# Moving x1 with its statistics and gate, and one low part, within VectorE's attention step

## The diff under test

Four moves within a step, with no work added or removed. On VectorE x1 and its gate term go from the start of the step to behind the first piece of the normalization, the statistics behind the second low part, the aggregate ahead of the second maxima, and the logits lg behind the mask. The low part of the third chunk group goes from behind the third maxima to right behind the second. On ScalarE, zr goes from ahead of the third group of exponentials to behind it.

```diff
@@ ScalarE @@
-                    if l == 0 and t.exists(NT):
-                        act.wait_ge(lg_d, t.done(T0))
-                        act.wait_ge(rs2, t.done(T0))
-                        wait(act, ra_d, t.done(RA0[l], RA[l], less=2 * RA[l]))
-                        f(zr[:, t.slot(2), :], lg[:, t.slot(2), :], ACT.Exp,
-                          scale=rstd[:, 1, t.slot(2):t.slot(2) + 1]).then_inc(z_d, 1)
                     t = s.at(-4)
...
                     exps(2)
                     t = s.at(-3)
+                    if l == 0 and t.exists(NT):
+                        act.wait_ge(lg_d, t.done(T0))
+                        act.wait_ge(rs2, t.done(T0))
+                        wait(act, ra_d, t.done(RA0[l], RA[l], less=2 * RA[l]))
+                        f(zr[:, t.slot(2), :], lg[:, t.slot(2), :], ACT.Exp,
+                          scale=rstd[:, 1, t.slot(2):t.slot(2) + 1]).then_inc(z_d, 1)
@@ VectorE @@
                     in_y = t.exists(NT)
-                    if in_y:
-                        dve.wait_ge(pv_d, t.done(T0))
...
-                        v.scalar_tensor_tensor(out=x1[:, t.slot(2), :], in0=YB[:, 0:D], scalar=scale,
...
-                        v.scalar_tensor_tensor(out=from_xy[:, t.slot(2), :], in0=YB[:, D:DG], scalar=scale,
...
                         v.reciprocal(rinv[:, r.slot(2), :], esum[:, r.slot(2), :]).then_inc(rc_d, 1)
-                    if in_y:
-                        dve.wait_ge(yc_d, t.done(T0))
-                        v.bn_stats(bst[:, 1, t.slot(2), :], x1[:, t.slot(2), :]).then_inc(st2, 1)
                     if s.c >= 0:
                         first_norm(s.at(1))
                     if in_a and l == 0:
                         after_a(1)
                         v.reciprocal(sig, den).then_inc(ra_d, 1)
-                    if in_y:
-                        gate(dve, "dve", st2, t.done(T0))
-                        wait(dve, sh2, t.done(T0, less=2))
-                        v.bn_aggr(mv[:, 1, t.slot(2), :], bst[:, 1, t.slot(2), :]).then_inc(ag2, 1)
                     if in_a and l == 0:
                         after_a(2)
                         v.tensor_tensor(biased, sig, eb[:], ALU.add).then_inc(ra_d, 1)
-                    if in_y:
...
-                        v.scalar_tensor_tensor(out=lg[:, t.slot(2), :], in0=gc[:, l, l, :], scalar=mv[:, 1, t.slot(2), 0:1],
...
                     if r.exists(NT):
                         normalize(0)
+                    if in_y:
+                        dve.wait_ge(pv_d, t.done(T0))
...
+                        v.scalar_tensor_tensor(out=x1[:, t.slot(2), :], in0=YB[:, 0:D], scalar=scale,
...
+                        v.scalar_tensor_tensor(out=from_xy[:, t.slot(2), :], in0=YB[:, D:DG], scalar=scale,
...
                     probs_low(1)
+                    if in_y:
+                        dve.wait_ge(yc_d, t.done(T0))
+                        v.bn_stats(bst[:, 1, t.slot(2), :], x1[:, t.slot(2), :]).then_inc(st2, 1)
...
+                    if in_y:
+                        gate(dve, "dve", st2, t.done(T0))
+                        wait(dve, sh2, t.done(T0, less=2))
+                        v.bn_aggr(mv[:, 1, t.slot(2), :], bst[:, 1, t.slot(2), :]).then_inc(ag2, 1)
                     n = s.at(2)
                     negmax(1)
+                    probs_low(2)
                     if r.exists(NT):
                         normalize(1)
                     if in_a:
                         after_a(TOP[l] + 4)
                         v.tensor_tensor(mask, oh[:, qa, 0, :], oh[:, qa, 1, :], ALU.add).then_inc(ra_d, 1)
+                    if in_y:
+                        dve.wait_ge(ag2, t.done(T0))
+                        dve.wait_ge(zy_d, t.done(T0))
+                        if l == 0:
+                            wait(dve, z_d, t.done(T0, less=2))
+                        v.scalar_tensor_tensor(out=lg[:, t.slot(2), :], in0=gc[:, l, l, :], scalar=mv[:, 1, t.slot(2), 0:1],
...
-                    probs_low(2)
                     if r.exists(NT):
                         normalize(2)
```

More of the change, by code:

```diff
@@ L1084, in attention @@
                     in_y = t.exists(NT)
-                    if in_y:
-                        dve.wait_ge(pv_d, t.done(T0))
-                        dve.wait_ge(xb_d, t.done(T0))
-                        wait(dve, x1_st[t.slot(2)], t.at(-2).dmas(2, R0))
-                        wait(dve, xn2_d, t.done(T0, less=2))
-                        v.scalar_tensor_tensor(out=x1[:, t.slot(2), :], in0=YB[:, 0:D], scalar=scale,
-                                               in1=xr[:, t.slot(2), :], op0=ALU.mult, op1=ALU.add).then_inc(yc_d, 1)
-                        dve.wait_ge(zx_d, t.done(T0))
-                        v.scalar_tensor_tensor(out=from_xy[:, t.slot(2), :], in0=YB[:, D:DG], scalar=scale,
-                                               in1=from_x[:, t.slot(4), :], op0=ALU.mult, op1=ALU.add).then_inc(zy_d, 1)
                     if in_a and l == 0:
@@ L1126, in attention @@
                         v.tensor_tensor(biased, sig, eb[:], ALU.add).then_inc(ra_d, 1)
-                    if in_y:
[L1128 to L1131, removed]
-                        v.scalar_tensor_tensor(out=lg[:, t.slot(2), :], in0=gc[:, l, l, :], scalar=mv[:, 1, t.slot(2), 0:1],
-                                               in1=from_xy[:, t.slot(2), :], op0=ALU.mult,
-                                               op1=ALU.subtract if l == 0 else ALU.add).then_inc(lg_d, 1)
                     if in_a:
@@ L1160, in attention @@
                         normalize(0)
+                    if in_y:
+                        dve.wait_ge(pv_d, t.done(T0))
+                        dve.wait_ge(xb_d, t.done(T0))
+                        wait(dve, x1_st[t.slot(2)], t.at(-2).dmas(2, R0))
+                        wait(dve, xn2_d, t.done(T0, less=2))
+                        v.scalar_tensor_tensor(out=x1[:, t.slot(2), :], in0=YB[:, 0:D], scalar=scale,
+                                               in1=xr[:, t.slot(2), :], op0=ALU.mult, op1=ALU.add).then_inc(yc_d, 1)
+                        dve.wait_ge(zx_d, t.done(T0))
+                        v.scalar_tensor_tensor(out=from_xy[:, t.slot(2), :], in0=YB[:, D:DG], scalar=scale,
+                                               in1=from_x[:, t.slot(4), :], op0=ALU.mult, op1=ALU.add).then_inc(zy_d, 1)
                     if in_b:
@@ L1192, in attention @@
                         v.tensor_tensor(mask, oh[:, qa, 0, :], oh[:, qa, 1, :], ALU.add).then_inc(ra_d, 1)
+                    if in_y:
[4 more added lines that the diff above has]
+                        v.scalar_tensor_tensor(out=lg[:, t.slot(2), :], in0=gc[:, l, l, :], scalar=mv[:, 1, t.slot(2), 0:1],
+                                               in1=from_xy[:, t.slot(2), :], op0=ALU.mult,
+                                               op1=ALU.subtract if l == 0 else ALU.add).then_inc(lg_d, 1)
                     if s.exists(NT):
```

## The program it belongs to

```python
x = x + tanh(g_xattn[0]) * xattn0(layernorm(x), ctx)
x = x + tanh(g_ffn[0])   * moe0(layernorm(x))   # gate: sigmoid(x @ gate_w.T), top 2 of score + expert_bias
x = x + tanh(g_xattn[1]) * xattn1(layernorm(x), ctx)
x = x + tanh(g_ffn[1])   * moe1(layernorm(x))   # gate: x @ wg, top 2, softmax over the two

def xattn(x, ctx):
    q, k, v = x @ Wq, ctx @ Wk, ctx @ Wv        # split in 16 heads
    return softmax(q @ k.T * 0.125) @ v @ Wo + bo
```

## Where the time went without the edit

| | |
|---|---|
| time, median of 3 runs | 1352.2 us (1351.21 to 1354.3) |
| profiled execution: time, span | 1351.28 us, 1349.6 us |
| busy: TensorE, VectorE, ScalarE, GpSimd | 92%, 77%, 63%, 49% of the span |
| busy of the 100 us from 200 us (layer 0): TensorE, VectorE, ScalarE | 96.53, 96.10, 81.93 us |
| busy of the 100 us from 780 us (layer 1): TensorE, VectorE, ScalarE | 93.37, 91.72, 79.15 us |
| start of rinv to start of the next, layer 0 and layer 1, most steps | 9.04 us, 9.38 us |
| VectorE idle ahead of x1 until YB is done, most steps, layer 0 and layer 1 | 0.31 us, 0.74 us |
| the same gap in the first steps, layer 0 and layer 1 | 1.43 and 0.87 us; 1.24, 0.95 and 0.87 us |
| start to start in layer 0: x1, its gate term, its statistics, their aggregate | 0.40, 0.13, 0.29, 0.12 us |

### Its profile

How to read it: one execution, slowest core, us unless ns; L and a number is a source line. 1 busy time by engine, 2 the same in 40 slices (tenths; PEclk the granted TensorE clock), 3 DMA queues, 4 the chain that set the end, 5 groups by cost and what they waited for, 6 DMA issues and landing times.

```text
span 1349.6 us, 35180 instructions
## 1 busy us (share of the span) xinstructions
PE 1236.7 (92%) x8236; PEld 1124.5 (83%) x8237; DVE 1036.0 (77%) x3925; ACT 852.2 (63%) x3115; POOL 665.7 (49%) x970
## 2 busy tenths in 40 slices
PE   8989999999857999999999899999997479999997
PEld 6979888888756999999998788888887469999996
DVE  4669999999997666666666689999999956666664
ACT  3558888888853666666664678777787434444442
POOL 2323666666753344444461245656557724444444
PEclk9989999999988999999998899999999689999999
DMA  7001222224444444444440112212154324544444
GB/s 202 14 12 44 81 73 68 81 80 130 155 149 135 68 76 78 72 78 72 74 89 9 32 51 74 79 62 80 60 167 152 119 58 77 81 75 79 76 74 52
DMA packets 98213, 110.95 MB, mean 82 GB/s; under 512 B 11824, under 2 KB 88880, under 8 KB 98096
## 3 DMA queue, kind: packets, MB, share of 16 engines
q1 hardware_dynamic: 71504, 73.68, 18.2%
q0 software_dynamic: 26592, 35.93, 15.9%
HBM read 62.05 MB, written 47.51 MB: 81 GB/s over the span
## 4 chain that ended last, share of the span: by engine, by line
PE 52%; DVE 31%; issue 9%; ACT 3%; DMA 2%; SPq 1%; POOL 1%; POOLq 1%; DVEq 0%; PEldq 0%; PEld 0%; ACTq 0%
PE SC L533 8%; PE SC L535 8%; PE SC L534 8%; DVE PTl L1047 7%; PE PT L762 5%; DVE EX L1105 4%; DVE nmx L1057 3%; PE YB L533 2%; PE MB L535 2%; PE MB L533 2%; PE MB L534 2%; PE SC L636 2%; ACT EX L867 2%; PE YB L535 2%; PE YB L534 2%
## 5 line engine op out<-in xcount | busy, mean ns | idle before, releaser
L867 ACT ACTIVATE EX<-SC,nmx 128x77 f32<-128x77 f32 x1024 | 318.8, 345 | 38.2 <-DVE nmx L1057 38.2
L867 ACT ACTIVATION_READ_ACCUMULATOR EX<-SC,nmx 128x1 f32 x1024 | 232.7, 227 | 0.0
L533 PE MATMUL YB<-VW,PTh 128*128 128x264 f32 x640 | 197.4, 308 | 33.9 <-DVE PTl L1047 33.9
L534 PE MATMUL YB<-VW,PTh 128*128 128x264 f32 x640 | 185.5, 290 | 0.0
L535 PE MATMUL YB<-VW,PTl 128*128 128x264 f32 x640 | 184.9, 289 | 0.0
L1553 POOL DMA_INDIRECT out<-yt,spot x71 | 110.1, 1550 | 151.4 <-DMA out<-yt,spot 83.3
L1553 POOL DMA_INDIRECT x_between<-yt,spot x71 | 109.7, 1544 | 150.9 <-DMA x_between<-yt,spot 112.4
L1508 POOL DMA_INDIRECT expert_rows_in<-xn,slot x128 | 136.6, 1067 | 64.1 <-issue 44.6
L533 PEld LDWEIGHTS YB<-VW,PTh 128*128 128x128 f32 x640 | 124.2, 194 | 46.3 <-DVE PTl L1047 46.2
L855 ACT ACTIVATE PTh<-PT 128x512 fp32r<-128x512 f32 (+1 forms) x192 | 103.2, 544 | 84.1 <-PE PT L654 84.1
L533 PE MATMUL SC<-A,xTh 128*128 128x462 f32 (+1 forms) x384 | 143.7, 374 | 2.6 <-DVE xTl L1180 2.1
(11 more groups left out here) (307 smaller groups left out, 3633.2 us busy)
## 6 DMA issues: line engine op xcount, KB each, us to landing
xgt<-expert_rows_in SPq DMA_DIRECT2D x142, 132.0 KB
Wraw<-in_up SPq DMA_DIRECT2D x16, 512.0 KB, 4.4
Wraw<-in_dn SPq DMA_DIRECT2D x16, 512.0 KB, 5.4
xin<-in_x SPq DMA_DIRECT2D x32, 128.0 KB, 2.2
xr<-in_x SPq DMA_DIRECT2D x32, 128.0 KB, 2.5
x_between<-x SPq DMA_DIRECT2D x32, 128.0 KB, 2.9
xin<-x_between SPq DMA_DIRECT2D x32, 128.0 KB, 2.1
xr<-x_between SPq DMA_DIRECT2D x32, 128.0 KB, 2.5
```

What stands on the lines that cost most here:

```text
L533: mm(ps, hi_w, hi_m, start=first, stop=False)
L534: mm(ps, hi_w, lo_m, start=False, stop=False)
L867: m = f(EX[:, q, h * NKEY:(h + 1) * NKEY], SC[g][:, k:k + NKEY], ACT.Exp, bias=nmx[:, q, h:h + 1], accum_out=esum[:, q, h:h + 1])
```

## Expected

VectorE was taken to bound the steps between fill and drain; +5.5 us in layer 0, -3.6 and -1.6 in layer 1, about 1.5 back and about 1 lost at the ends summed to about zero: 1352 us, range 1342 to 1359.

## Measured

Change in run time: -0.36%.

The changed kernel took 1348.62 us (median of 20 runs, 1345.74 to 1353.92) beside 1353.32 us for the kernel before (20 runs): ratio 0.9964, interval 0.9954 to 0.9974.

The account below looks back on a forecast made before the run.

Parts of the forecast that it names:

- The gap ahead of x1 goes: VectorE's wait for YB ahead of x1, 0.31 us in layer 0 and 0.74 us in layer 1, would be removed.
- TensorE's slack: Between fill and drain, TensorE was said to have slack while VectorE bounds the step; no size given.
- A loop closes through the second maxima: Maxima, exponentials, start of VectorE's next step, maxima would set the step: 9.29 us in layer 0, 9.23 us in layer 1.
- Layer 1's stretch: VectorE in layer 1, rinv to the end of the second maxima: 5.50 us, less 0.64, plus 0.95.
- Layer 0 loses 5.5 us in its middle steps: Layer 0's loop of 9.29 us would be 0.25 us slower for some 22 steps, +5.5 us.
- Layer 1 gains 3.6 us, and 1.6 us from three long masks: Layer 1: 0.15 us faster for 24 steps, -3.6 us; three steps with a 0.7 us mask lose their surplus, -1.6.
- The first steps give 1.5 us back: The first steps, with gaps near 1 us, would gain about 1.5 us.
- The drain and the steps with weights cost 1 us: The drain and the steps with weights would together lose about 1 us.
- the sum: All gains and losses over the kernel together: about zero.
- The two end terms: First steps giving about 1.5 us back, and drain and steps with weights costing about 1 us.
- The strongest way to a slower end: Layer 0 loses 5.5 us, layer 1's loop closes as late as YB's wait did: near 1357 us; slower 0.31.
- zr decide layer 0: If zr does not hold den, the loop stays open and part of both gaps goes: 1343 us for half.

## Looking back

### Why the prediction was nearly right, and where its sum failed

The main cause of the outcome: the change replaces one ring of waits by another, and in layer 1 it also takes a stretched instruction out of VectorE's step. Before, VectorE had to wait for YB at the start of its step (0.31 us in layer 0, 0.74 us in layer 1). After, x1 and its gate term, about 0.53 us, stand between rinv and the second maxima, and the step is second maxima, ten exponentials, start of VectorE's next step, second maxima. That this ring sets the step was shown with one extra instruction of 0.33 us: behind the maxima it left the steps at 9.23 and 9.15 us, ahead of them it made them 9.56 and 9.47 us, and VectorE's only waits are those for ScalarE. The middle steps went from 9.04 to 9.23 us in layer 0 and from 9.38 to 9.15 us in layer 1.

Most of layer 1's gain is not the difference of the two rings. In the kernel before, 16 of its 23 middle steps took 9.37 to 9.40 us, and in them VectorE's one-hot instruction oh lasted 0.34 to 0.35 us instead of 0.16, beside GpSimd's addition of the bias. In two more oh lasted 0.65 to 0.67 us (9.71 and 9.67 us), in three the mask lasted 0.70 to 0.75 us instead of 0.15 (9.75 to 9.78 us), and in the two where neither was stretched the step took 9.19 and 9.20 us, with the same wait of 0.74 us for YB. Compared with 23 steps of 9.19 to 9.20 us, the stretched instructions make 5.7 of the 6.9 us that layer 1's middle steps gained; the rings alone, 9.19 to 9.20 against 9.15 us, make about 1.2. In the changed kernel the addition comes later and neither instruction is stretched. This is read from the kernel's own steps; no run moved the addition alone.

Step by step:

- The gap ahead of x1 goes: right, but moving x1 without the early low part loses time. The low part moved alone removed the gap in layer 0 (8.6 to 8.8 us a step). Moving x1 with its gate term, statistics and aggregate while the low part stayed also removed the gap, yet made the kernel 3.6% slower, because TensorE then waits 1.41 us for the low part and the first low part of the next step waits for TensorE's turn-over. The prediction named this part but gave it no time of its own. TensorE's slack, which it took for granted, was small in layer 0: busy for 96.53 us of 100, beside VectorE's 96.10.
- A loop closes through the second maxima: right in mechanism. Its length was forecast as 9.29 us in layer 0 and 9.23 us in layer 1; it came out at 9.23 and 9.14. ScalarE's part was met (3.42 forecast, 3.41 measured; 3.38 and 3.39). VectorE's stretch up to the maxima was sized 0.08 and 0.10 us too long: 5.87 against 5.79, 5.81 against 5.71. Most of that is the first norm, whose successor started 0.31 us behind it before and 0.25 to 0.27 us after, and the maxima, 0.62 and 0.60 us.
- Layer 1's stretch came out near in part by luck. Its 5.50 us from rinv to the maxima's end were read in one of the three steps with a long mask, in which oh lasted 0.16 us. In a step with oh at 0.35 us it is 5.67 us (844.95 to 850.62), and the same sum gives a loop of 9.40 us, no gain at all. That the change would move GpSimd's addition away from oh was not foreseen.
- Layer 0 loses 5.5 us in its middle steps: 23 steps lost 4.4 us (207.9 to 212.3 us). The dependent chain that was priced in is there: sig, biased and max start 0.23 and 0.20 us apart.
- Layer 1 gains 3.6 us, and 1.6 us from three long masks: 23 steps gained 6.9 us (217.2 to 210.3 us). The 1.6 us are the masks' own excess, three times 0.55; those three steps were only 0.37 to 0.40 us longer than the most frequent 9.38, as oh was short in them, so by the step lengths the term was 1.1. The surplus over the forecast is the shorter loop.
- The first steps give 1.5 us back: wrong, they cost 0.4 us (32.44 to 32.61 us and 31.90 to 32.11 us up to the fifth rinv). The ring closes there too: rinv waits 0.65 to 0.98 us in the third to fifth steps of layer 1.
- The drain and the steps with weights cost 1 us: wrong. The steps with weights gained 2.0 us (44.65 to 43.43 and 43.87 to 43.07 us), and what lies outside the layers' steps cost 0.9.

So the step that failed is the sum: about zero was forecast, and the terms of the profiled executions add up to 4.4 - 6.9 + 0.4 - 2.0 + 0.9 = -3.2 us (1349.6 to 1346.4). Two loops 0.06 and 0.08 us too long, over some 23 steps each, make about 3 us of the difference. The two end terms, each wrong in sign, nearly cancel, which is luck.

The strongest way to a slower end, layer 1's new wait as late as the old one, didn't come: it ends 0.23 us earlier. Nor does zr decide layer 0: with zr back ahead of the third group of exponentials layer 0 still took 9.14 to 9.19 us a step, waiting for the exponentials instead.

What the change leaves on the table shows in the low part moved by itself: 1341.64 us, ratio 0.9897 (0.9871 to 0.9923). There x1 and its gate term stay out of the ring and layer 0 runs at 8.6 to 8.8 us. In layer 1 that kernel takes 9.43 to 9.50 us in most steps, where the changed one takes 9.15: oh is stretched to 0.66 us or more beside GpSimd's bias addition, while x1's move shifts that addition away from it. The low part alone with that addition at another place was not tried.

Left open: why the first norm's successor starts some 0.05 us earlier, and why the steps with weights became shorter.

### What to carry to other kernels

In a software pipeline an idle gap tells which ring of waits is the longest now, not what its removal is worth: write down the next ring before moving work, with the distance between each result that another engine waits for and the point where that engine's answer is needed. Work moved from behind such a result to ahead of it lengthens that ring, though no engine does more; the extra instruction of 0.33 us did so by its whole duration. To find out which ring holds a step, put one spare instruction behind and ahead of the suspected result: the side that costs nothing is outside the ring. Read the waits beside it, since two rings can share a stretch. And before a step is taken as typical, compare the length of each of its instructions with that of the same instruction in other steps: one that is stretched in most steps looks like work.

### What the hardware showed beyond that

In layer 1 of the kernel with the low part moved alone, VectorE's oh, 16 elements a partition, took 0.66 to 0.68 us instead of 0.16 in 18 of 23 steps. In each of these it started 0.08 to 0.11 us after GpSimd began to add 128x256 values in SBUF (0.73 to 0.74 us), and it ended 0.02 to 0.04 us after that addition did. In three other steps oh started 0.01 to 0.03 us after the addition and kept its 0.16 to 0.17 us; there the addition took 0.77 to 0.80 us. In layer 1 of the kernel before, oh took 0.34 to 0.35 us in most steps, and three masks 0.70 to 0.75 us; one of these masks started 0.51 us into a GpSimd addition of 1.18 us and ended within 0.03 us of it. The third maxima, which read PSUM, took 0.46 us during that addition in layer 0 of the changed kernel, and 0.46 us apart from it in the kernel before. The Trainium skill, "SBUF — State Buffer", section "Who interferes with whom", says that VectorE and GpSimd share one pair of ports under an exclusive lock, and that nothing else contends among the engines; the stretched instructions here agree.

A chain of dependent small VectorE instructions started 0.20 to 0.23 us apart (sig, biased, max), while independent ones of the same size started 0.07 to 0.12 us apart.
